# First stage of a two-block gated attention kernel: folded query-key weights and work moved between engines

**Trace summary.** How to read it: one execution, slowest core, us unless ns; L and a number is a source line. 1 busy time by engine, 2 the same in 40 slices (tenths; PEclk the granted TensorE clock), 3 DMA queues, 4 the chain that set the end, 5 groups by cost and what they waited for, 6 DMA issues and landing times.

```text
span 388.4 us, 7568 instructions
## 1 busy us (share of the span) xinstructions
PE 319.3 (82%) x2403; PEld 250.0 (64%) x2403; DVE 263.0 (68%) x870; ACT 201.7 (52%) x411; POOL 161.6 (42%) x293
## 2 busy tenths in 40 slices
PE   1898973558888999999999999988799999999800
PEld 0687762113335878787877787764489899999700
DVE  4788885898876888797979797947746222322216
ACT  1465752648536567565665656565244444354404
POOL 4613251802727001408163534436627654454510
PEclk9999995667999699999999999999999999999965
DMA  7865725551100111101010101002666878877155
GB/s 200 300 236 214 286 35 70 79 112 32 27 15 0 42 24 30 32 22 48 22 52 22 49 22 50 8 23 87 177 198 184 283 222 231 249 214 231 35 182 163
DMA packets 30619, 43.77 MB, mean 113 GB/s; under 512 B 5075, under 2 KB 24086, under 8 KB 30198
## 3 DMA queue, kind: packets, MB, share of 16 engines
q1 hardware_dynamic: 25798, 35.71, 32.0%
q0 software_dynamic: 3008, 6.23, 5.1%
q10 hardware_dynamic: 1776, 1.38, 1.1%
HBM read 21.99 MB, written 15.01 MB: 95 GB/s over the span
## 4 chain that ended last, share of the span: by engine, by line
PE 42%; POOL 17%; issue 17%; DVE 13%; DMA 7%; ACT 2%; DVEq 1%; POOLq 0%; SPq 0%; ACTq 0%
PE bank L1464 38%; POOL y_rows L673 11%; DMA k_all<-k_hi 4%; POOL k_all L316 2%; DMA y_in<-y_rows 2%; DVE xn L929 2%; DVE nmax L1194 1%; POOL sorted_rows L618 1%; PE bank L1740 1%; POOL x L559 1%; PE bank L1755 1%; DMA x<-in_x 1%; POOL rstd L501 1%; DVE h L1108 1%; PE bank L1506 1%
## 5 line engine op out<-in xcount | busy, mean ns | idle before, releaser
L836 ACT ACTIVATE probs<-bank 128x512 f32<-128x512 f32 x128 | 71.0, 596 | 43.9 <-PE bank L1464 43.3
L1194 DVE TENSOR_REDUCE nmax<-bank 128x2 f32<-128x512 f32 x128 | 81.8, 679 | 4.4 <-PE bank L1464 3.7
L847 ACT ACTIVATE hid<-bank,wbuf 128x256 f32<-128x256 f32 x92 | 39.4, 474 | 48.8 <-PE bank L1464 48.8
L673 POOL DMA_INDIRECT y_rows<-yout,to_row x46 | 44.0, 957 | 38.5 <-DVE yout L1410 30.0
L1464 PE MATMUL bank<-q_st,k_quad 128*128 128x256 f32 x256 | 55.9, 308 | 0.8 <-ACT probs L836 0.7
L1464 PE MATMUL bank<-k_quad,q_st 128*128 128x256 f32 x256 | 53.6, 295 | 0.9 <-DVE nmax L1194 0.4
L1464 PEld LDWEIGHTS bank<-q_st,k_quad 128*128 128x128 f32 x256 | 38.5, 192 | 12.0 <-ACT probs L836 11.2
L1464 PE MATMUL bank<-wbuf,hid 128*128 128x128 f32 x368 | 44.9, 275 | 0.5 <-DVE yout L1410 0.5
L1464 PE MATMUL bank<-xg_t,wbuf 128*128 128x256 f32 x184 | 44.1, 382 | 1.5 <-DMA wbuf<-in_moe_pack 1.3
L1464 PEld LDWEIGHTS bank<-wbuf,hid 128*128 128x128 f32 x368 | 43.0, 192 | 0.8 <-DVE yout L1410 0.7
L1464 PEld LDWEIGHTS bank<-k_quad,q_st 128*128 128x128 f32 x256 | 40.4, 196 | 3.5 <-DVE nmax L1194 2.2
(11 more groups left out here) (239 smaller groups left out, 591.7 us busy)
## 6 DMA issues: line engine op xcount, KB each, us to landing
wbuf<-in_moe_pack SPq DMA_DIRECT2D x23, 578.0 KB, 4.0
sorted_rows<-zeros SPq DMA_DIRECT2D x15, 572.0 KB, 4.1
k_quad<-k_all SPq DMA_DIRECT2D x64, 48.0 KB
xg<-sorted_rows SPq DMA_DIRECT2D x23, 132.0 KB, 3.5
ctx_in<-in_ctx SPq DMA_DIRECT2D x8, 128.0 KB, 2.5
x<-in_x SPq DMA_DIRECT2D x4, 256.0 KB, 4.5
k_all<-k_hi SPq DMA_DIRECT2D x16, 64.0 KB
k_all<-k_lo SPq DMA_DIRECT2D x16, 64.0 KB
```

The costliest lines, as they stand in the source:

```text
L673: pool.indirect_dma_start(out=y_rows[:, :], out_offset=bass.IndirectOffsetOnAxis(ap=to_row[n % NAMES][:, i:i + 1], axis=0), in_=yout[n % Y ...
L836: act.activation(probs[quad % 2][:, j, :, :], bank[2 + j % 2][:, :] .rearrange("p (r s) -> p r s", r=2), ACT.Exp, scale=SC1)\
L847: act.activation(hid[n % 2][:, ch, :], bank[ch][:, 0:SLOT], ACT.Gelu, bias=wbuf[n % WB][:, B1P + ch:B1P + ch + 1]).then_inc(sem("gelued"), 1)
L1194: dve.tensor_reduce(nmax[m.par][:, gp, qt, :, j], bank[QUERY_BANKS[u % 3]][:, :].rearrange("p (r s) -> p r s", r=2), AX.X, ALU.max, negate ...
```

**Old kernel.**

| | us |
|---|---|
| median of 3 runs | 390.59 (389.17 to 390.69) |
| the profiled execution's own time | 390.2 |
| its span | 388.4 |
| TensorE busy | 319.3 (82%) |
| VectorE busy | 263.0 (68%) |
| ScalarE busy | 201.7 (52%) |
| GpSimd busy | 161.6 (42%) |

**Computes.**

```python
x = x + tanh(g_xattn[0]) * L0_xattn(layernorm(x), ctx, ctx, WK, WQ, WV)   # first stage
x = x + tanh(g_ffn[0])   * L0_ffn(layernorm(x), ...)                      # its norm and maxima are in the first stage
x = x + tanh(g_xattn[1]) * L1_xattn(layernorm(x), ctx, ctx, ...)
x = x + tanh(g_ffn[1])   * L1_ffn(layernorm(x), ...)

def L0_xattn(inputs_for_keys, inputs_for_values, inputs_for_queries, WK, WQ, WV):   # called with (layernorm(x), ctx, ctx)
    keys    = einsum('bsd,de->bse', inputs_for_keys, WK)      # from layernorm(x)
    values  = einsum('bsd,de->bse', inputs_for_values, WV)    # from ctx
    queries = einsum('bsd,de->bse', inputs_for_queries, WQ)   # from ctx
    scores  = einsum('bqe,bke->bqk', queries, keys) / sqrt(d_k)
    scores  = where(k_idx > q_idx, -inf, scores)
    return einsum('bqk,bke->bqe', softmax(scores), values)
```

**Modification.** The query and key weights of the first attention are multiplied with each other once, so that the scores are (context times folded weights) times normalised rows, and the projection of the keys is left out. The first norm goes from VectorE to GpSimd from batch 2 on. The copy of the second attention's values out of PSUM goes from VectorE to ScalarE. In the first step the context is transposed and projected ahead of the rows of x, among products of constants that are not used. On VectorE the second norm and the low part of the keys stand behind the maxima, and the statistics of blocks 2 and 3 and the scales of the feed-forward weights stand in steps 0 and 1. On TensorE the second norm's transposes stand behind the product of the second attention's keys.

```diff
-        qk0 = [sb(f"qk0_{i}", [P, 512], scope=a) for i in range(2)]
+        w0_t = sb("w0_t", [P, 2 * DM], scope=a)
+        wqk = sb("wqk", [P, DM], scope=a)
+        q0 = [sb(f"q0_{i}", [P, SEQ], scope=a) for i in range(2)]
...
+            def first_rows(n):
+
+                pool.wait_ge(sem("cx_turned"), n - 1)
+                pool.wait_ge(sem("rstd_done"), LN1 + n // 2 + 1)
+                for i in range(2):
+                    j = 2 * n + i
+                    ins = pool.tensor_scalar(xn1[n % 2][:, i, :], x[:, j * P:(j + 1) * P], mv1[:, j, 0:1],
+                                             rstd1[:, j:j + 1], ALU.subtract, ALU.mult)
+                ins.then_inc(sem("xn1_ready"), 1)
+
+            first_rstd(0)
...
+            for k in range(1, TILES // BT):
+                first_rstd(k)
+                if k == 1:
+                    first_rows(2)
...
             for b in range(BATCH):
+                if b + 3 < BATCH:
+                    first_rows(b + 3)
                 rstd_of(LN2 + b + 1, mv[b % 2], var_eps[b % 2], rstd[b % 2], 2)
...
+            def first_a():
+
+                act.wait_ge(sem("first_turned"), 1)
+                act.activation(cx_t[0][:, 0:256], bank[0][:, 0:256], ACT.Copy).then_inc(sem("first_copied"), 1)
+                act.wait_ge(sem("first_turned"), 2)
+                act.activation(w0_t[:, :], bank[7][:, 0:2 * DM], ACT.Copy).then_inc(sem("first_copied"), 1)
+                act.wait_ge(sem("first_turned"), 3)
+                act.activation(wqk[:, :], bank[7][:, 2 * DM:3 * DM], ACT.Copy).then_inc(sem("first_copied"), 1)
+                act.wait_ge(sem("v_projected"), 1)
+                act.activation(v0[0][:, :], bank[2][:, 0:256], ACT.Copy).then_inc(sem("v0_ready"), 1)
+                act.wait_ge(sem("cx_turned"), 1)
+                act.activation(cx_t[0][:, 256:512], bank[0][:, 256:512], ACT.Copy).then_inc(sem("cx_ready"), 1)
+                act.activation(v1[:, 0:2, :].rearrange("p i n -> p (i n)"), bank[2][:, 256:512], ACT.Copy)\
+                   .then_inc(sem("v1_ready"), 1)
+                act.wait_ge(sem("k1_projected"), 1)
+                act.wait_ge(sem("cols_set"), 1)
+                act.activation(k_hi[:, 0:SEQ], bank[3][:, 0:256], ACT.Identity,
+                               bias=cols[:, BKC:BKC + 1]).then_inc(sem("k_hi_done"), 1)
...
@@ -695,9 +735,12 @@
                     wait(act, sem("attended0"), b.n - 1)
                     act.activation(probs0_t[b.par][:, :], bank[5][:, 0:384], ACT.Copy)\
                        .then_inc(sem("probs0_t_ready"), 1)
-                if m.valid:
+                if is_step(s, -1):
+                    first_a()
+                elif m.valid:
                     act.wait_ge(sem("cx_turned"), m.n + 1)
                     wait(act, sem("k1_projected"), m.n - 1)
+                    wait(act, sem("scored"), m.n - 1)
                     act.activation(cx_t[m.par][:, :], bank[0][:, :], ACT.Copy).then_inc(sem("cx_ready"), 1)
                 if s.valid:
                     act.wait_ge(sem("nmax0_done"), s.n + 1)
@@ -708,23 +751,23 @@
                                    bias=nmax0[s.par][:, 1:2], accum_out=rsum0[s.par][:, 1:2])\
                        .then_inc(sem("probs0_done"), 1)
                 if m.valid:
-                    act.wait_ge(sem("qk0_projected"), m.n + 1)
+                    act.wait_ge(sem("q0_projected"), m.n + 1)
                     wait(act, sem("scored"), m.n - 1)
-                    act.activation(qk0[m.par][:, :], bank[1][:, :], ACT.Copy).then_inc(sem("qk0_ready"), 1)
-                if m.valid:
+                    act.activation(q0[m.par][:, :], bank[1][:, 0:256], ACT.Copy).then_inc(sem("q0_ready"), 1)
+                if m.valid and not is_step(s, -1):
                     act.wait_ge(sem("v_projected"), m.n + 1)
                     wait(act, sem("attended0"), m.n - 1)
                     act.activation(v0[m.par][:, :], bank[2][:, 0:256], ACT.Copy).then_inc(sem("v0_ready"), 1)
+                    act.activation(v1[:, :, :].rearrange("p i n -> p (i n)")[:, ds(m.n * SEQ, SEQ)],
+                                   bank[2][:, 256:512], ACT.Copy).then_inc(sem("v1_ready"), 1)
+                if m.valid and not is_step(s, -1):
+                    act.wait_ge(sem("k1_projected"), m.n + 1)
+                    act.activation(k_hi[:, ds(m.n * SEQ, SEQ)], bank[3][:, 0:256], ACT.Identity,
+                                   bias=cols[:, BKC:BKC + 1]).then_inc(sem("k_hi_done"), 1)
                 if o.valid:
                     act.wait_ge(sem("xn2_turned"), o.n + 1)
                     act.activation(xn2_t[:, ds(o.n * SEQ, SEQ)], bank[7][:, 0:256], ACT.Copy)\
                        .then_inc(sem("xn2_t_ready"), 1)
-                if m.valid:
-                    if isinstance(s.it, int) and s.n == -1:
-                        act.wait_ge(sem("cols_set"), 1)
-                    act.wait_ge(sem("k1_projected"), m.n + 1)
-                    act.activation(k_hi[:, ds(m.n * SEQ, SEQ)], bank[3][:, 0:256], ACT.Identity,
-                                   bias=cols[:, BKC:BKC + 1]).then_inc(sem("k_hi_done"), 1)
                 if isinstance(s.it, int) and s.n == -1:
 
                     act.wait_ge(sem("g_landed"), 64)
@@ -960,16 +1003,10 @@
                 if start:
                     dve.wait_ge(sem("rstd_done"), LN1 + 1)
                     first_rows(0, 0)
-                    for k in range(1, 4):
-                        first_norm(k)
+                    first_rows(1, 1)
                     dve.wait_ge(sem("cols_turned"), 1)
                     dve.tensor_copy(cols[:, :], bank[6][:, 0:64]).then_inc(sem("cols_set"), 1)
-                    first_rows(1, 1)
-                elif (s + 2).valid:
-
-                    dve.wait_ge(sem("rstd_done"), LN1 + 4)
-                    wait(dve, sem("cx_turned"), s.n + 1)
-                    first_rows((s + 2).n, s.par)
+                    first_norm(1)
                 if s.valid:
                     dve.wait_ge(sem("consts_set"), 2)
                     dve.wait_ge(sem("scored"), s.n + 1)
@@ -979,6 +1016,15 @@
                 if b.valid:
                     dve.wait_ge(sem("probs0_done"), b.n + 1)
                     dve.reciprocal(rinv0[b.par][:, 0:2], rsum0[b.par][:, :]).then_inc(sem("rinv0_done"), 1)
+                if s.valid:
+                    dve.wait_ge(sem("masked"), s.n + 1)
+                    dve.tensor_reduce(nmax0[s.par][:, 0:1], scores0[s.par][:, 0:128], AX.X, ALU.max, negate=True)
+                    dve.tensor_reduce(nmax0[s.par][:, 1:2], scores0[s.par][:, 128:384], AX.X, ALU.max, negate=True)\
+                       .then_inc(sem("nmax0_done"), 1)
+                    dve.wait_ge(sem("k_hi_done"), s.n + 1)
+                    dve.scalar_tensor_tensor(k_lo[:, ds(s.n * SEQ, SEQ)], bank[3][:, 0:256], cols[:, BKC:BKC + 1],
+                                             k_hi[:, ds(s.n * SEQ, SEQ)].bitcast(F32), ALU.add, ALU.subtract)\
+                       .then_inc(sem("k_split"), 2)
                 if o.valid:
 
                     dve.wait_ge(sem("rstd_done"), o.n + (LN2 + 1))
@@ -986,12 +1032,6 @@
                     for i in range(2):
                         ins = norm(xn2[o.par][:, i * P:(i + 1) * P], x[:, ds(o.n * SEQ + i * P, P)], o.par, i)
                     ins.then_inc(sem("xn2_ready"), 1)
-                if s.valid:
-                    dve.wait_ge(sem("masked"), s.n + 1)
-                    dve.tensor_reduce(nmax0[s.par][:, 0:1], scores0[s.par][:, 0:128], AX.X, ALU.max, negate=True)
-                    dve.tensor_reduce(nmax0[s.par][:, 1:2], scores0[s.par][:, 128:384], AX.X, ALU.max, negate=True)\
-                       .then_inc(sem("nmax0_done"), 1)
-                if o.valid:
                     dve.wait_ge(sem("xn2_ready"), o.n + 1)
                     dve.tensor_reduce(amax0[:, ds(o.n, 1)], xn2[o.par][:, :], AX.X, ALU.max,
                                       apply_absolute_value=True).then_inc(sem("amax_part"), 1)
@@ -1009,18 +1049,12 @@
                     dve.wait_ge(sem("x1_done"), b.n + 1)
                     halves_of(b.par, 2, b.n * SEQ)
                 if is_step(s, 0):
+                    first_norm(2)
+                    first_norm(3)
+                if is_step(s, 1):
                     weight_scales()
-                if m.valid:
-                    dve.wait_ge(sem("v0_ready"), m.n + 1)
-                    dve.tensor_copy(v1[:, :, :].rearrange("p i n -> p (i n)")[:, ds(m.n * SEQ, SEQ)],
-                                    bank[2][:, 256:512]).then_inc(sem("v1_ready"), 1)
                 if b.valid:
                     variances_of(b.n + (LN2 + 1), b.par, 2)
-                if m.valid:
-                    dve.wait_ge(sem("k_hi_done"), m.n + 1)
-                    dve.scalar_tensor_tensor(k_lo[:, ds(m.n * SEQ, SEQ)], bank[3][:, 0:256], cols[:, BKC:BKC + 1],
```

(98 more changed lines are left out.)

**Predicted.** The prediction took one loop through all engines to bound the first stage. Start 4.8 plus steps 3.2 minus tail 0.5 gave 7.5 us saved, so 383.0 us, range 380.0 to 386.5.

**Outcome.** Run time went down by 1.3%.

With the change the kernel took 385.06 us (median of 4 runs, 384.51 to 385.85) against 390.64 us before on the same chip: a ratio of 0.9865 (95% interval 0.9843 to 0.9888), 5.6 us less. The profiled execution took 384.77 us, its span is 383.0 us against 388.4. Busy times moved little: TensorE 317.0 us, VectorE 258.7, ScalarE 203.0, GpSimd 171.5 (10 us more than before).

What follows compares the result with a forecast made beforehand.

Steps and rivals of the forecast that it cites:

- The start: Beginning of the first stage: the first mask was to come at 11.3 us instead of 16.15, a gain of 4.8 us.
- step 0: From the first mask to the second: 4.2 us, longer for taking block statistics that ran in the idle start.
- The steps: First stage, first mask to last: seven steps were to take 33.6 us against 36.8, a gain of 3.2 us.
- step 1: From the second mask to the third: 6.0 us, longer for taking in added work such as the weights' maxima.
- The later steps: First stage's steps behind the first two: 4.6 to 4.7 us each, against 5.26 us a step before.
- Three engines: In the first stage's steps, three engines were to stand near 4.3 to 4.5 us of work a step.
- the loop through the values' copy: First stage's loop through projections and values' copy was to open, saving VectorE about 0.55 us of waiting a step.
- The tail: End of the first stage: 0.5 us given back, as the keys' low part stands ahead of the last residuals.
- the shift of all that follows: Behind the first stage, global maximum and keys' slots were to shift whole, by 7.5 us.
- GpSimd as the strongest risk: First stage: GpSimd's norms hold up transposes, steps grow from 5.26 to 6.5 us, about 392.8 us; slower had chance 0.04.

**Why the total was right and its parts were not.**

**The main cause of the measured gain.** The change saved 5.6 us because the first stage's steps became shorter. A step is counted here from VectorE's mask on the scores of one batch to its mask on those of the next: from the third mask to the last it took 4.36 us instead of 5.48. Most of it comes from three moves together, the first norm from VectorE to GpSimd, the copy of the second attention's values from VectorE to ScalarE, and the second norm behind the maxima and the projections: with all three undone and the rest of the change kept, the kernel took 0.9973 of the time before instead of 0.9865, so they carry 4.2 us. The rest shortens the later steps too, by 0.57 us each, but nets only 1.1 us (1 - 0.9973, times 390), as it reaches the third mask 0.7 us later than the kernel before and loses another 0.9 between the last mask and the stage's end (where the maximum over all partitions starts). Alone, undoing the norm's move cost 4 us (half of it ahead of the third mask), the order 2.6 us, the copy's move 1 to 2 us (1.1 in the trace); they overlap and can't be added.

**The start (forecast: 4.8 us gained at the first mask, at 11.3 us; wrong).** The first mask came at 14.54 us, 1.5 us earlier than before, and by the third mask 0.1 us was left. The step that failed is the end of the first norm, taken at 8 us as in the kernel before, where the pair of pieces took 0.61 us. The change also put GpSimd's memsets of constants right behind the first reciprocal roots, which is when VectorE makes this norm: its two pieces took 3.04 and 2.85 us, overlapping, and the pair was done at 10.5 us, just behind the last memset at 10.34. With the memsets made to wait until the norm was written, each piece took 0.34 us, the first mask came at 11.91 and the kernel took 379.96 us against 389.61 before, a ratio of 0.9744; the slow norm, with the clock that fell behind it, costs the change 4.7 us (the difference of the two ratios; 4.75 at the stage's end in the traces). The rest of this step of the forecast stood: 3 us were put between the norm and the first mask, and with the memsets moved it was 3.3 (8.58 to 11.91). The Trainium skill says in SBUF — State Buffer, section Who interferes with whom, that VectorE, in modes which a tensor_scalar such as this norm's pieces can enter, uses a port pair that it shares with GpSimd, that whichever engine issues first has the pair for its whole instruction, and that "the other fully blocks". The trace agrees, with a memset that starts at 7.32 us, a piece that starts at 7.38 and takes 3.04 us, and its end only behind a row of memsets that follow each other; which mode the piece ran in, no run here shows.

The trace of before had the warning: the norm of batch 2 at 14.96 us had two pieces in 1.19 us instead of 0.61, and one took 1.14 us, while GpSimd was filling the same constants from 12.98 to 16.0. It was read as a piece that falls away, not as one that shows what a memset does to its neighbour. The two pieces in that trace (count, then shortest, median and longest in ns):

```profile
L955 DVE TENSOR_SCALAR xn<-x,mv_first,rstd_first x2: 953/1047/1141, 14.9 to 15.2; 128x128 f32<-128x128 f32 x2
```

**The clock (not forecast).** TensorE waited 2.3 us for the late norm, and its granted clock read 0.57 from 12 to 20 us, where it was 1.00 before. With ten more unused products in the gap, the norm as late as ever, the clock fell later: the scores of batch 0 took 0.89 us instead of 1.62, and the stage ended 1.05 us earlier. With the memsets moved, the clock stayed at 1.00 from 12 to 20 us. So step 0 (first mask to second), forecast at 4.2 us, took 5.95 with the slow norm and 3.87 without it: the clock and the late start, not the statistics of x that moved into it, made it long.

**The steps (forecast: 3.2 us; measured: 4.2).** The first two steps were under-priced together (10.9 us measured, 10.2 forecast), by two misses that go opposite ways: step 0 took 5.95 instead of 4.2, and step 1, with the weights' maxima in it, 4.93 instead of 6.0. The later steps were over-priced: 4.6 to 4.7 forecast, 4.36 measured. Three engines were to stand near 4.3 to 4.5 us of work a step; one did, TensorE with 4.25, while VectorE had 3.96 and ScalarE 3.49. That the loop through the values' copy would open was right: VectorE's waits for it, 1.6 us in 17 before, are gone. Part of the shorter step was credited to the wrong thing. With the three moves undone a step still took 4.91 us, so 0.57 of the 1.12 us came from what was left (among it the folded weights, which save one product and half of a ScalarE copy, and the keys' low part behind the maxima; the runs don't part these), and undoing the order alone brought waits of 2.1 us in 17 for GpSimd's roots, which weren't in the sum.

**The tail (forecast: 0.5 us given back) and the shift of all that follows (forecast: whole) held.** The last mask is 5.8 us earlier, and the second norm's last transposes end in the chain at 57.81 us against 63.02, 5.2 us earlier, so 0.6 was given back. The reason given stood too: the keys' low part is on the chain behind the last mask now, at 48.37 us for 0.39. The global maximum starts 5.5 us earlier, and the span ends 5.4 us earlier.

**GpSimd as the strongest risk (norms in line behind the roots; forecast 392.8 us): it did not come.** A piece of the norm takes GpSimd 0.79 us and VectorE 0.35, so a batch costs 1.6 us there, but TensorE never waited for them in the steady steps, and GpSimd was busy for 13.8 of the 17 us from 26 to 43. Its 392.8 us don't follow from the terms given either: seven steps of 6.5 us instead of 5.26, with the start and the tail as forecast, give 395.0 (390.6 + 8.7 - 4.8 + 0.5).

**Luck in the total.** The kernel's time came out within 2.1 us of the forecast (383.0) because a start that gained 3.3 us too little was partly made up by steps that gained 1 us more. That is two errors in part cancelling, and no confirmation of the sum.

**What to carry to other kernels.**

When work of one engine moves, look at what now runs beside the critical instruction on its neighbour: fills of constants that nobody needs for tens of microseconds (the first of these is next touched at 42.8 us) belong where VectorE is not making the piece on the path. A row whose duration is twice that of its twins may be a measurement of a neighbour, and is worth explaining before it is taken out of a sum. A saving at the start of a pipeline is better booked at the third step than at the first: here 1.5 us gained at the first mask were 0.1 at the third. After the change TensorE is recorded as the fullest engine of the steady steps (21.27 of 21.78 us), so a next change there should ask what it takes from TensorE, and not only from VectorE; no run here tried that.

**What the runs showed of the hardware.**

A VectorE subtract-and-multiply of 128x128 f32 from SBUF to SBUF took 0.34 us alone and up to 3.04 us beside a row of GpSimd memsets; it did not get in between two of them. Two other kinds of VectorE's work did not suffer: with the memsets moved, the statistics of x ran beside them from 9.13 us on, four in 0.86 us as without them, and in the kernel before, the keys' low part (from PSUM) took 0.48 us beside them at 14.54 us as it did later on. The memsets of 128x512 themselves took the same 0.51 to 0.52 us either way. On GpSimd such a subtract-and-multiply took 0.79 to 0.82 us.
